# The mask of one score bank copied by VectorE instead of ScalarE, in a four-layer graph network

### What does this kernel compute?

```python
def attention(x, w, mask):            # layer A (L0) and, with biases, layer B (L1); 8 heads of 32
    q, k, v = heads(x @ wq), heads(x @ wk), heads(x @ wv)
    s = q @ k.T * 32 ** -0.5          # layer A: masked where adj == 0; layer B: + (1 - adj) * -1e9
    return softmax(s) @ v @ wo + bias
x = layernorm(x + o + layernorm(o) * gamma + beta)     # layer A, o = attention(x)
x = layernorm(x + attention(x))                        # layer B
x = layernorm(x + norm_adj @ (x @ w) + bias)           # layer C, graph convolution
x = layernorm(x + max_j relu(A_j + (C - A)_i))         # layer D, A = adj @ x, C = A + b
```

### What does the change do?

The copy of the mask into score bank 3 is issued by VectorE, directly behind the reciprocals `invert(u - 1, 1)` of the unit before. It waits for the same exponentials. A call for unit 0 on ScalarE, which did nothing, goes too.

```diff
--- before.py
+++ after.py
@@ ScalarE's program @@
-            def seed_scores(u, g):
-
-                if u == 0:
-                    return
-                act.wait_ge(exp_done[g], NB * u)
-                nc.scalar.copy(scores[g][:], mask[units[u][0]][:].rearrange("p a b -> p (a b)")).then_inc(seeded[g], 1)
...
             exps(0, 1, 2)
-            seed_scores(1, 3)
             save_q(1)
...
             exps(1, 1, 3)
-            seed_scores(0, 3)
             save_k(2)
-            seed_scores(2, 3)
             save_probs(1, 0)
...
                 if is_unit(u, "B"): save_k(u)
-                if is_unit(u, "B"): seed_scores(u, 3)
                 if is_unit(u - 1, "B"): exps(u - 1, 1, 0)
...
                 if is_unit(u - 4, "B"): save_pool_hi(u - 4)
-                if is_unit(u, "A"): seed_scores(u, 3)
                 if is_unit(u, "A"): save_k(u)
...
             save_k(last_unit - 1)
-            seed_scores(last_unit - 1, 3)
             save_pooled(9)
...
             save_q(last_unit)
-            seed_scores(last_unit, 3)
             save_k(last_unit)
@@ VectorE's program @@
+            def seed_scores(u, g):
+
+                dve.wait_ge(exp_done[g], NB * u)
+                if u == 1:
+                    dve.wait_ge(masks_ready, 1)
+                nc.vector.tensor_copy(scores[g][:], mask[units[u][0]][:].rearrange("p a b -> p (a b)")).then_inc(seeded[g], 1)
...
             invert(0, 1)
+            seed_scores(1, 3)
             input_lo(2)
...
             invert(1, 1)
+            seed_scores(2, 3)
             statistics("A", 0)
...
                 if is_unit(u - 1, "A"): invert(u - 1, 1)
+                if is_unit(u - 1, "A"): seed_scores(u, 3)
                 if is_unit(u - 2, "B"): add_resid("B", "proj", u - 2)
                 if is_unit(u - 1, "B"): invert(u - 1, 1)
+                if is_unit(u - 1, "B"): seed_scores(u, 3)
                 if is_unit(u - 2, "A"): statistics("A", u - 2)
...
             invert(last_unit - 2, 1)
+            seed_scores(last_unit - 1, 3)
             statistics("A", last_unit - 3)
...
             invert(last_unit - 1, 1)
+            seed_scores(last_unit, 3)
             normalise_c(last_unit - 4)
```

### Where does the old version spend its time?

The page is one execution under the profiler, slowest core; times in us unless marked ns, Lnnn a source line. Parts: engine busy times, 40 slices in busy tenths (PEclk is TensorE's granted clock), DMA queues, the critical chain, the costliest instruction groups (busy, mean ns, idle before and its releaser), DMA issues.

```text
span 242.4 us, 6593 instructions; the slowest of 8 cores (239.9 to 242.5 us)
## 1 busy us (share of the span) xinstructions
PE 217.5 (90%) x2354; PEld 188.1 (78%) x2354; DVE 197.5 (81%) x510; ACT 201.0 (83%) x743; POOL 149.6 (62%) x159
## 2 busy tenths in 40 slices
PE   7799999999999999999999999999999999893730
PEld 3778797989788989898979798889888878772510
DVE  0634679988858787979899989998999969899985
ACT  2449999999899989998999899989999999662520
POOL 1033346664666466756687749764877396978673
PEclk9999999999999999999999999999999999998555
DMA  5778000010100010000001000100001000010012
GB/s 144 185 126 214 16 3 26 22 46 1 37 9 3 0 47 6 0 3 0 3 3 46 3 0 3 38 8 4 1 3 43 3 1 3 1 43 0 26 63 88
DMA packets 7726, 7.70 MB, mean 32 GB/s; under 512 B 519, under 2 KB 7694, under 8 KB 7694
## 3 DMA queue, kind: packets, MB, share of 16 engines
q1 hardware_dynamic: 7694, 7.28, 11.4%
HBM read 5.18 MB, written 2.10 MB: 30 GB/s over the span
## 4 chain that ended last, share of the span: by engine, by line
PE 31%; ACT 23%; DVE 21%; POOL 13%; issue 9%; POOLq 0%; DVEq 0%; ACTq 0%
ACT probs L719 14%; PE ring L356 8%; POOL probs L1336 5%; PE ring L406 5%; PE ring L431 5%; PE scores L396 4%; ACT pT L733 3%; POOL rstd_I L1356 2%; PE ring L469 2%; PE ring L419 2%; DVE neg_max L996 2%; DVE stats_I L1028 2%; DVE pre_sum L1069 2%; PE scores L304 1%; PE ring L339 1%
## 5 line engine op out<-in xcount | busy, mean ns | idle before, releaser
L1336 POOL TENSOR_TENSOR probs<-probs,inv_denom 128x512 f32<-128x512 f32 x64 | 65.7, 1047 | 57.4 <-DVE inv_denom L1002 57.4
L719 ACT ACTIVATE probs<-scores,neg_max 128x128 f32<-128x128 f32 x256 | 93.1, 422 | 0.5 <-DVE neg_max L996 0.5
L719 ACT ACTIVATION_READ_ACCUMULATOR probs<-scores,neg_max 128x1 f32 x256 | 66.9, 261 | 0.0
L996 DVE TENSOR_REDUCE neg_max<-scores 128x4 f32<-128x512 f32 x64 | 40.9, 681 | 6.3 <-PE scores L396 6.3
L733 ACT COPY pT<-ring 128x512 f32<-128x512 f32 x64 | 37.3, 630 | 8.1 <-PE ring L406 7.8
L406 PE MATMUL ring<-ident,probs 128*128 128x128 f32 x256 | 36.1, 277 | 3.0 <-POOL probs L1336 2.4
L406 PEld LDWEIGHTS ring<-ident,probs 128*128 128x128 f32 x256 | 28.3, 140 | 8.7 <-issue 4.4
L396 PE MATMUL scores<-kT,qT 32*128 32x128 f32 x512 | 20.7, 286 | 0.9 <-ACT kT L704 0.6
L396 PEld LDWEIGHTS scores<-kT,qT 32*128 32x128 f32 x512 | 17.1, 186 | 5.4 <-issue 4.4
L419 PE MATMUL ring<-pT,v 128*32 128x128 f32 x512 | 18.7, 277 | 0.6 <-ACT pT L733 0.6
L1002 DVE RECIPROCAL inv_denom<-denom 128x8 f32<-128x8 f32 x32 | 6.3, 198 | 13.9 <-ACT probs L719 13.7
(11 more groups left out here) (139 smaller groups left out, 622.4 us busy)
## 6 DMA issues: line engine op xcount, KB each, us to landing
x_in_A<-in_x SPq DMA_DIRECT2D x8, 256.0 KB, 2.8
out<-result SPq DMA_DIRECT2D x7, 256.0 KB, 2.1
stage_A<-in_L_gnn_w_qkv SPq DMA_DIRECT2D x3, 256.0 KB, 5.5
stage_A<-in_L_gnn_w_proj SPq DMA_DIRECT2D x1, 256.0 KB, 6.8
stage_B<-in_L_gnn_Wq SPq DMA_DIRECT2D x1, 256.0 KB, 9.4
stage_B<-in_L_gnn_Wk SPq DMA_DIRECT2D x1, 256.0 KB, 11.8
stage_B<-in_L_gnn_Wv SPq DMA_DIRECT2D x1, 256.0 KB, 10.0
stage_B<-in_L_gnn_Wo SPq DMA_DIRECT2D x1, 256.0 KB, 11.0
```

The lines of the kernel that those rows point to most:

```text
L719: last = nc.scalar.activation(probs[s][:, b, h, :], scores[g][:, slot * P:(slot + 1) * P], ACT.Exp, bias=neg_max[s][:, g, slot:slot + 1], ...
L996: nc.vector.tensor_reduce(neg_max[u % 2][:, g, :], scores[g][:].rearrange("p (n k) -> p n k", k=P), AX_X, ALU.max, negate=True).then_inc(m ...
L1336: tt(probs_, probs_, by, ALU.mult).then_inc(probs_ready[b * FC + c], 1)
```

### How fast was the old version?

| | before |
|---|---|
| time, median of 3 | 244.35 us (243.31 to 244.37) |
| profiled execution, its own time | 244.33 us |
| its span, slowest core | 242.4 us (cores 239.9 to 242.5) |
| PE (TensorE) busy | 217.5 us, 90% |
| ACT (ScalarE) busy | 201.0 us, 83% |
| DVE (VectorE) busy | 197.5 us, 81% |
| POOL (GpSimd) busy | 149.6 us, 62% |
| chain that ended last, by engine | PE 31%, ACT 23%, DVE 21%, POOL 13%, issue 9% |

### Faster or slower?

Change in run time: +3.2%.

The change makes the kernel slower: 252.22 us (252.0 to 252.33, 4 runs) against 244.36 us, a ratio of 1.032 with a 95% interval of 1.0292 to 1.0348, so 7.9 us more. The profiled execution took 252.23 us, its span is 250.4 us. The granted clock of the cores is 0.949 to 0.958, as before, so the clock has no part in it.

What follows compares the result with a forecast made beforehand. From 106 us VectorE and ScalarE were taken as nearly full, with the path crossing each B step on VectorE. Three pairs' 2.0 us plus 0.5 in the last units minus 1.2 gave +1.3, 245.6 us, range 242.6 to 248.0.

Steps and rivals of the forecast that it cites:

- One copy's length on VectorE: Each mask copy moved to VectorE was put at 0.65 us, estimated from VectorE's other passes over a 128x512 bank.
- So it adds its 0.65 us: In each B step the copy stands just ahead of z_B on VectorE's path, adding its full 0.65 us.
- VectorE idles before the next reciprocal, so I count nothing: The copy for an A unit delays the row maxima, but VectorE's idle time absorbs it: no cost counted.
- Three pairs pay: Between 106 and 181 us three pairs of units each lose 0.65 us, 2.0 us in all.
- Together 1.2 us back: Taking ScalarE's casts at 23.75 us (0.49 us on the chain) and 196.3 us away returns 1.2 us together.
- some 0.5 us more: In the last units of the kernel, the copies cost some 0.5 us beyond the three pairs.
- Taking it away returns nothing there: ScalarE's old B cast was beside VectorE's stretch from z_C to x_in_C, so its removal returns nothing there.

### Why was the prediction wrong?

The prediction was 245.6 us, 1.3 us slower; the time was 252.2, 7.9 us slower and outside the range of 242.6 to 248.0. The direction was right, the size was not.

The main cause of the outcome is that VectorE's in-order work sets the time of a pair of units (one of layer A, one of layer B) in the middle of the kernel, and that the two copies, 0.67 us each, delay such a pair by 1.74 us, from 25.50 to 27.24. They cost their own length and, behind them, push short VectorE instructions under GpSimd's. With the eight copies for layer B alone on VectorE the kernel took 248.8 us (+4.5), with the seven for layer A alone 247.25 us (+2.9), and with all of them 252.2 us (+7.9). A VectorE reduction of nearly the same length (0.63 us) that nothing waits for, put at the same places while ScalarE kept its copies, cost about as much: 249.1 us (+4.7) and 247.7 us (+3.3).

- One copy's length on VectorE, estimated at 0.65 us: right, 0.67.
- "So it adds its 0.65 us" for a B copy, ahead of z_B, the sum with layer B's residual: right as far as it went, 0.66 us in each pair. The term left out what the shift does behind it, and this step failed. var_eps_B, which adds a constant to two variances per partition and takes 0.17 us when free, missed the gap between two GpSimd instructions and was held until the second ended, 1.10 us instead of 0.48. That is 0.56 us more in two of the three pairs and about 0.4 in the last. With GpSimd's residual add moved out of the way it took 0.17 us, and the pair 26.65 us instead of 27.24. The timeline before already had the sign, a small VectorE instruction of 0.48 us that ended with GpSimd's.
- "VectorE idles before the next reciprocal, so I count nothing" for an A copy: this step failed. The idle time is there, first before and then after:

```profile
142.26 0.20 DVE L1002 RECIPROCAL inv_denom<-denom 128x8 f32<-128x8 f32 x1 [0.77 <-ACT probs L719]
```

```profile
147.05 0.20 DVE L995 RECIPROCAL inv_denom<-denom 128x8 f32<-128x8 f32 x1 [0.37 <-ACT probs L719]
```

The gap took up only 0.40 us of the shift, since what ends it moves along. It ends with ScalarE's exponentials, and those wait for what stands behind the copy: for the row maxima, and for TensorE's score products, which wait for the copy itself. The A copy cost 0.54 us in each pair, and the idle reduction alone cost the same 0.54. With the A copies moved ahead, so that TensorE no longer waited, the kernel with all copies on VectorE came only from 252.2 to 251.1 us.
- "Three pairs pay", 2.0 us in all: mis-sized. They pay 1.76, 1.74 and 1.52 us, 5.0 us in all. And from 57 to 106 us, where TensorE is busiest and nothing was counted, another 1.7 us were lost, 0.8 of it in the first of the two pairs, after 0.8 up to 57 us. In the second of these pairs the B copies alone cost nothing and the A copies alone 0.5 us, but both together 0.9; there the halves do not add up, and why stays open.
- "Together 1.2 us back" from the first and the last cast of ScalarE, against "some 0.5 us more" for the last units: nearly nothing came back. At 57 us the kernel was already 0.8 us late, and from the last pre_sum (the residual sum of layer A) to the end it took 60.6 us instead of 60.1. The first cast stood on the chain with 0.49 us, but without it the chain comes over TensorE's mask product, which ends at 24.72 us. From the reciprocals just before (23.95 us before, 24.13 after) to the first pre_sum (32.68 and 32.83) only 0.03 us came back.
- "Taking it away returns nothing there" for ScalarE's copies: right. It was off the path: with the idle reductions at the B copies' places and all copies left on ScalarE, the kernel is within 0.3 us of the one with the B copies moved.

In sum: +0.8 up to 57 us, +1.7 up to 106, +5.0 in the three pairs up to 182, and +0.4 to the end make 7.9 us. The three pairs are taken apart by the runs. How the losses before 106 us come about is not shown.

### What carries over to other kernels?

Here work put on the engine that sets the period cost its own length plus what the shift pushed into a collision. Look for short instructions just behind it whose duration already varies with what another engine does. An idle gap is full slack for a shift only if what ends the gap doesn't itself depend on the shifted work, so follow the releaser of the gap back along its chain before counting on it. And an idle instruction of the same size at the intended place is a cheap way to price a move, without the dependences of the real one.

### What did the runs show of the hardware?

A VectorE tensor_scalar on 128x2 f32 in SBUF takes 0.17 us alone and up to 1.12 us when a GpSimd tensor_tensor of 128x512 is running; it then ends within 0.03 us of GpSimd's end, in three different pairs of instructions (var_eps_B behind resid_B, var_eps_D behind resid_B, and var_eps_A behind the scaling of the probabilities, at 140.33 us with GpSimd's scaling ended at 140.31). So the hold isn't in proportion to the VectorE instruction: two elements per partition wait as long as the other's instruction has left. VectorE's copies into PSUM, 128x512 from bf16, ran beside the same GpSimd instructions in 0.665 to 0.675 us each. The idle reduction, bf16 in SBUF to SBUF, was not held either (0.63 us beside the scaling), so lying in PSUM is not the only way to be free of it.

A longer tensor_scalar slows down too, in both kernels: the second of the two x_in_D, 128x256 f32, takes 1.39 us instead of 0.41 while GpSimd computes z_D (145.69 to 146.98 us in the kernel before), which starts ahead of it. It ends 0.15 us behind z_D.

The Trainium skill, page "VectorE: DVE Perf Modes", section "Why PSUM operands drop a tier", says that an operand in PSUM rules out the mode that uses both SBUF ports. That fits the copy, which was never held in any of the 15 rows.
